# A fused attention and feed-forward block: the beginning ordered by need on all engines, identity transposes in four TensorE waits, the last two batches reordered, the last result in four transfers

## Chip, cores and metric

The kernel runs on one core of one Trainium2 chip. The metric is the device time in microseconds (us) of one execution. The kernel before takes 411.96 us, the median of three runs (411.71 to 413.07).

## What is computed

Sixteen batches of 1024 tokens by 256 channels go through layer norm, an attention of 16 heads whose weights come from a softmax over the heads, a residual sum, a second layer norm, a linear layer with a small pooled term, and a second residual sum. Cut to what matters:

```python
w = (layernorm(x) @ W_qkv.T)                    # to heads: B, 16, N, 16
w_normed = w / max(norm over tokens, 1e-12)
Pi = softmax(sum(w_normed**2, -1) * temp, axis=heads)
Pi_n = Pi / (sum over tokens of Pi + 1e-8)
dots = einsum('bhn,bhnd->bhd', Pi_n, w * w)
out = -(w * Pi) / (1 + dots)
x = x + out @ W_out.T + b_out
y = layernorm(x)
x = x + y @ weight.T + pooled(y) @ disha
```

## The kernel before

A batch is eight tiles of 128 tokens. Every fp32 product is made of three passes over parts of reduced mantissa: an operand is split into `_hi` (a rounding copy by ScalarE) and `_lo` (the rest, a subtraction on VectorE or GpSimd). The stages of a batch `b`, each with its engine:

- statistics of the tiles (`first_stats`, VectorE), their inverse deviation (`half_rstd`, GpSimd), `normalise` (ScalarE writes `xn`), eight transposes per half batch into `stage` (`stage_xn`, TensorE), `staged_hi` (ScalarE) and `staged_lo` (VectorE).
- `project_w(b, g)`, four groups of twelve products of 512 columns; group g goes to bank g % 3 of `acc`; `save_w` (ScalarE) writes the square and the copy out of it.
- `coefficient_step` (VectorE, four small steps) makes `coef` from the squares' sums. `logit_strips` and `logit_tokens` (TensorE) make the logits with `save_rows` (ScalarE) between them. The softmax is `softmax_top`, `softmax_shift`, `exponents` (ScalarE), `softmax_sum`, `softmax_inverse`, `softmax_scale`, `pi_high` (ScalarE), `softmax_low`.
- `pi_to_rows` (TensorE) transposes the weights, `save_pi_rows` and `own_rowsums` (ScalarE) copy them out, `spread_pi(b, c)` (TensorE) spreads them over one half c of the channels into `spread`, `head_totals` sums them.
- `attention_sums`, three `attention_hop` and `attention_u` (VectorE) give `u_ch` for one half c; there is one `spread`, so `spread_pi(b, 1)` waits for `attention_u(b, 0)`. `u_high` (ScalarE) and `split_u` (GpSimd or VectorE) split it.
- `project_y(b, k)`, four pairs of tiles, twelve products of 256 columns a pair; `residual` (VectorE) subtracts it from the input to give `x1`, after GpSimd has added the bias to the input (`add_bias`); `second_stats`, `half_rstd`, `stage_half` of `x1`, and the splits into `x1t_hi`, `x1t_lo`.
- `ffn(b, k)`, four pairs, `save_z` (ScalarE), `result` (GpSimd), and a transfer of the batch to memory by SyncE. For the last batch `last_result` (VectorE) does both.

The loop is a software pipeline. Step i does the projection of batch i, the attention of batch i-1 and the linear layer of batch i-2; the first two batches, and the last two, stand outside of it in an order written by hand. Each engine runs its own list, in the order of the code, and they meet at counting semaphores; a wait holds up all that stands behind it on its engine. TensorE's list begins with 44 transposes of the identity (`WARM`), whose output nobody reads. Steps 2 to 15 have TensorE's work in one fixed order.

In the code of before, the lists of the beginning are the plain calls ahead of `def step` in the blocks of `scalar`, `vector` and `tensor` and the function `first_steps` in that of `gpsimd`; the order of the end is the lines from `b, q = B - 1` (`vector`) and `b = B - 1` (`tensor`) on.

Of the kernel before, what the change touches and what calls it, by code (L numbers as in the profile page):

```python
# [37 lines left out]
P = 128  # L38
# [5 lines left out]
def preln_block(nc, x, w_qkv, temp, w_out, b_out, ffn_weight, disha, out):  # L44
# [22 lines left out]
    FIRST_ACT = 2  # L67

    with ExitStack() as ctx:
# [141 lines left out]
        u_lo_ready = sem("u_lo_ready")  # L211
        y_done = sem("y_done")
# [44 lines left out]
        def _(sp):  # L257
# [12 lines left out]
            def step(i, s):  # L270
# [31 lines left out]
            for q in range(2):  # L302
                sp.wait_ge(stored[q], 16 * (B // 2 + 1 + (q == (B - 1) % 2)))

        @block.gpsimd
        def _(pool):
# [97 lines left out]
            def first_steps():  # L404
# [17 lines left out]
                add_bias(2)  # L422
# [5 lines left out]
        def _(act):  # L428
# [30 lines left out]
            def u_high(b, c):  # L459
# [3 lines left out]
                nc.scalar.activation(u_hi[:, c], u_ch[:, c], ACT.Copy).then_inc(u_hi_ready, 1)  # L463

# [93 lines left out]
            normalise(3, 1, 3, 0)

            def step(i, s):  # L560

                sums = there(i - 2) and not last(i - 2)
                staged_hi(x1t_staged, 2 * (i - 2) + 1, half(x1t_hi, 0), x1t_hi_ready)
                if there(i):
                    save_w(i, s % 2, 0)
                    save_w(i, s % 2, 1)
                if last(i - 1):
# [3 lines left out]
                if there(i):  # L571
                    save_w(i, s % 2, 2)
                if there(i - 1) and not last(i - 1):
                    u_high(i - 1, 0)
                if there(i):
                    save_w(i, s % 2, 3)
                if there(i + 1):
# [3 lines left out]
                if there(i - 1):  # L581
# [25 lines left out]
        def _(dve):  # L607
# [11 lines left out]
            def centre_rows(raw, mean, negmean, chain, count, centred):  # L619

                nc.vector.tensor_reduce(mean[:], raw[:], AX.X, ALU.add).then_inc(chain, 1)
                dve.wait_ge(chain, count + 1)
                nc.vector.tensor_scalar(negmean[:], mean[:], -1.0 / D, None, ALU.mult).then_inc(chain, 1)
                dve.wait_ge(chain, count + 2)
                for c in range(CH):
                    nc.vector.tensor_scalar(raw[:, c], raw[:, c], negmean[:, c:c + 1], None,
                                            ALU.add).then_inc(centred, 1)

            def fold_weights():
# [10 lines left out]
                centre_rows(raw_f, f_mean, f_negmean, f_chain, CH, f_centred)  # L640
# [129 lines left out]

            def last_result():
# [121 lines left out]
            for t in range(HT, HT + 2):  # L893
                first_stats(2, 2, t)
            softmax_low(0)
            staged_lo(xt_hi_ready, 4, half(xt_lo, 1), half(xt_hi, 1), xt_lo_ready)
            for t in range(HT + 2, TILES):
                first_stats(2, 2, t)
            attention_sums(0, 0, 0)
            for n in range(3):  # L900
                attention_hop(0, 0, n)
            attention_u(0, 0, 0)
            for t in range(HT):
                first_stats(3, 3, t)
            attention_sums(0, 0, 1)
            coefficient_step(1, 1, 0)
            for n in range(3):
                attention_hop(0, 1, n)
                coefficient_step(1, 1, n + 1)
            attention_u(0, 0, 1)  # L910
            for t in range(HT, TILES - 1):
                first_stats(3, 3, t)
# [347 lines left out]
```

## Time and profile before

| | |
|---|---|
| median of three runs | 411.96 us (411.71 to 413.07) |
| profiled execution, its own time | 413.41 us |
| its span, first to last instruction | 411.7 us |
| mean granted TensorE clock | 0.983 of full |
| busy: TensorE, VectorE, ScalarE, GpSimd | 95%, 82%, 70%, 74% |
| moved | 17.76 MB in, 16.78 MB out |

The profile is of one execution. The timeline lists the instructions of an engine in order of time, like ones merged, with the idle time before them and what ended it; the windows give each engine's busy time and the granted TensorE clock of a stretch; the chain of waits leads back from the last instruction to what released each.

### The profile page before, as it was taken

Reading aid. Unit: us, or ns where it says so; the run is one execution under the profiler, and the core shown is the slowest. Engines: PE = TensorE matmul, PEld = TensorE weight load, DVE = VectorE, ACT = ScalarE, POOL = GpSimd, SP = SyncE. Lnnn points to the kernel's source line nnn. Section 1 sums busy time; section 2 is a strip of 40 time slices with the busy share of each in tenths; the row PEclk is TensorE's granted clock in tenths of the full one; section 3 lists DMA queues with packets and bytes.
Section 4 is the critical chain, followed back from the end, with each engine's and each line's share of the span. In section 5 each row is a group of like instructions: output and inputs, shape, how many; then the busy total and the mean of one; then the engine's idle time right before and its main releaser. Section 6 shows DMA issues by size and latency. Waiting matters only on the chain.

```text
span 411.7 us, 8236 instructions
## 1 busy us (share of the span) xinstructions
PE 392.0 (95%) x2980; PEld 357.5 (87%) x2980; DVE 337.0 (82%) x833; ACT 288.6 (70%) x633; POOL 304.5 (74%) x310
## 2 busy tenths in 40 slices
PE   8877799999999999999999999999999999998896
PEld 8655789989898999989898999989898999987785
DVE  5989598888888898888888898898888896777774
ACT  3685479695977869695977869696977869483430
POOL 2407768979697888979797888969797888764632
PEclk9998699999999999999999999999999999999899
DMA  7600020411305050411305050311405020202022
GB/s 264 224 18 1 2 102 2 157 50 77 129 2 206 2 204 2 147 60 65 140 2 206 0 206 0 142 65 51 156 2 204 2 103 2 103 2 102 2 102 103
DMA packets 6248, 35.07 MB, mean 85 GB/s; under 512 B 896, under 2 KB 1856, under 8 KB 2368
## 3 DMA queue, kind: packets, MB, share of 16 engines
q1 hardware_dynamic: 5856, 34.21, 22.2%
q8 instruction: 24, 0.39, 0.4%
q10 hardware_dynamic: 352, 0.33, 0.3%
q14 instruction: 16, 0.13, 0.1%
HBM read 17.76 MB, written 16.78 MB: 84 GB/s over the span
## 4 chain that ended last, share of the span: by engine, by line
PE 85%; DVE 8%; ACT 2%; issue 1%; DMA 1%; POOL 1%; DVEq 0%; ACTq 0%; SPq 0%; POOLq 0%
PE acc L1043 45%; PE acc L1032 19%; PE stage L994 12%; PE logit L1079 4%; PE spread L1105 3%; DVE ln_stats L680 2%; PE logit L994 1%; DVE xt_lo L611 1%; DMA x_tok<-in_L_attn_x_dram 1%; DVE x L792 1%; ACT w_sq L455 1%; DVE ln_stats L801 1%; DVE x1t_lo L611 1%; ACT xn L503 0%; POOL ln_rstd L357 0%
## 5 line engine op out<-in xcount | busy, mean ns | idle before, releaser
L339 POOL TENSOR_TENSOR x<-x,z_scaled 128x512 f32<-128x512 f32 x60 | 77.9, 1311 | 16.5 <-ACT z_scaled L473 16.5
L326 POOL TENSOR_TENSOR u_lo<-u_ch,u_hi 128x1024 fp32r<-128x1024 f32 x29 | 69.8, 2406 | 13.7 <-ACT u_hi L463 13.7
L331 POOL TENSOR_TENSOR x_tok<-x_tok,bias 128x2048 f32<-128x2048 f32 x16 | 73.7, 4611 | 0.0
L1043 PE MATMUL acc<-wo_hi,u_hi 128*128 128x256 f32 x256 | 55.1, 297 | 3.0 <-DVE u_lo L768 2.0
L445 ACT ACTIVATE x1t_hi<-stage 128x1024 fp32r<-128x1024 f32 x31 | 31.8, 1027 | 36.2 <-PE stage L994 36.1
L792 DVE TENSOR_TENSOR x<-x_tok,acc 128x512 f32<-128x512 f32 x64 | 42.2, 678 | 16.9 <-PE acc L1043 16.9
L1043 PE MATMUL acc<-wf_hi,x1t_hi 128*128 128x256 f32 x256 | 54.8, 296 | 0.1
L357 POOL TENSOR_TENSOR ln_rstd<-ln_var,neg_half 128x8 f32<-128x8 f32 (+1 forms) x32 | 51.5, 1610 | 2.5
L1043 PE MATMUL acc<-wo_hi,u_lo 128*128 128x256 f32 x256 | 52.4, 287 | 0.0
L1043 PE MATMUL acc<-wo_lo,u_hi 128*128 128x256 f32 x256 | 52.4, 287 | 0.0
L503 ACT ACTIVATE xn<-x_tok,ln_rstd 128x256 f32<-128x256 f32 x116 | 49.6, 508 | 3.7 <-POOL ln_rstd L357 3.6
L1043 PE MATMUL acc<-wf_hi,x1t_lo 128*128 128x256 f32 x256 | 51.9, 284 | 0.0
L1043 PE MATMUL acc<-wf_lo,x1t_hi 128*128 128x256 f32 x256 | 51.7, 284 | 0.0
L473 ACT ACTIVATE z_scaled<-acc,ln_rstd 128x256 f32<-128x256 f32 x120 | 48.6, 481 | 2.3 <-PE acc L1043 2.2
L801 DVE BATCH_NORM_STATS2 ln_stats<-x 128x6 f32<-128x256 f32 x128 | 49.2, 415 | 0.6
L740 DVE SCALAR_TENSOR_TENSOR w_sq<-w_sq,spread 128x1024 f32<-128x1024 f32 x32 | 39.0, 1218 | 12.0 <-PE spread L1105 11.8
L680 DVE BATCH_NORM_STATS2 ln_stats<-x_tok 128x6 f32<-128x256 f32 x128 | 44.8, 413 | 2.2 <-DMA x_tok<-in_L_attn_x_dram 2.2
L455 ACT ACTIVATE w_sq<-acc 128x512 f32<-128x512 f32 x64 | 38.2, 597 | 11.8 <-PE acc L1032 10.0
L611 DVE TENSOR_TENSOR xt_lo<-stage,xt_hi 128x1024 fp32r<-128x1024 f32 x32 | 39.0, 1219 | 8.6 <-ACT xt_hi L445 8.6
L611 DVE TENSOR_TENSOR x1t_lo<-stage,x1t_hi 128x1024 fp32r<-128x1024 f32 x31 | 37.9, 1222 | 9.0 <-ACT x1t_hi L445 9.0
L1043 PEld LDWEIGHTS acc<-wf_hi,x1t_hi 128*128 128x128 f32 x256 | 39.8, 191 | 6.3 <-issue 5.8
L1032 PE MATMUL acc<-xt_hi,wq_hi 128*128 128x512 f32 x128 | 42.9, 417 | 1.3 <-DVE wq_lo L615 1.2
(114 smaller groups left out, 903.9 us busy)
## 6 DMA issues: line engine op xcount, KB each, us to landing
x_tok<-in_L_attn_x_dram SPq DMA_DIRECT2D x15, 1024.0 KB, 5.6
out_dram<-x SPq DMA_DIRECT2D x15, 1024.0 KB, 4.2
x_tok<-in_L_attn_x_dram SPq DMA_DIRECT2D x2, 512.0 KB, 5.8
out_dram<-x SPq DMA_DIRECT2D x2, 512.0 KB, 2.6
raw_q<-in_L_attn_W_qkv_dram ACTq DMA_DIRECT2D x1, 256.0 KB, 5.5
raw_f<-in_L_ffn_weight_dram SPq DMA_DIRECT2D x1, 256.0 KB, 5.1
raw_o<-in_L_attn_W_out_dram SPq DMA_DIRECT2D x1, 256.0 KB, 5.4
bias<-in_L_attn_b_out_dram SPq DMA_DIRECT2D x1, 128.0 KB
```

The source lines that it names most:

```text
L326: nc.gpsimd.tensor_tensor(u_lo[:, c], u_ch[:, c], u_hi[:, c].bitcast(F32), ALU.subtract).then_inc(u_lo_ready, 1)
L331: nc.gpsimd.tensor_tensor(x_tok[:, slot], x_tok[:, slot], bias[:].unsqueeze(1).to_broadcast([P, TILES, D]), ALU.add).then_inc(biased, 1)
L339: nc.gpsimd.tensor_tensor(x1[:, q, pair], x1[:, q, pair], z_scaled[:, pair], ALU.add).then_inc(out_ready, 1)
L357: nc.gpsimd.tensor_tensor(ln["rstd"][:, q, ts], ln["var"][:, q, ts], neg_half[:, ts], ALU.pow).then_inc(rstd_ready, 1)
L473: ins = nc.scalar.activation(z_scaled[:, t], acc[:, (1 + k) % 3, j * D:(j + 1) * D], ACT.Copy, scale=ln2["rstd"][:, q, t:t + 1])
L503: ins = nc.scalar.activation(xn[:, t], x_tok[:, slot, t], ACT.Copy, scale=ln1["rstd"][:, q, t:t + 1])
L611: nc.vector.tensor_tensor(dst, src, hi.bitcast(F32), ALU.subtract).then_inc(done, 1)
L680: ins = nc.vector.bn_stats(ln1_stats[:, slot % 2, t], x_tok[:, slot, t])
L801: ins = nc.vector.bn_stats(ln2_stats[:, q, t], x1[:, q, t])
L994: return nc.tensor.transpose(dst, src, ident[0:n, 0:n])
L1032: ins = nc.tensor.matmul(acc[:, g % 3], w[:, d, chan], xt[:, d, cols], start=(n == 0 and d == 0), stop=(n == 2 and d == CH - 1))
L1043: ins = nc.tensor.matmul(acc[:, bank, j * D:(j + 1) * D], a[:, c, tok], w[:, c], start=(n == 0 and c == 0), stop=(n == 2 and c == CH - 1))
```

## The change

In the beginning (ahead of step 2, and in step 2):

- VectorE: the folding of the feed-forward weights stands ahead of the coefficients of batch 0, without its last part (`centre_f`), which comes behind them. `wf_lo` moves behind the softmax of batch 0. The statistics of batches 2 and 3 are spread out. The coefficients of batch 1 come behind the second half of the attention of batch 0, no longer between its steps. `split_u` of batch 0 is done in two halves of the tokens. `staged_lo` number 6 moves into step 2.
- ScalarE: `exponents(0)` ahead of `wf_hi`; the rows of the softmax weights ahead of `save_w(1, 1)`; `normalise(2)` behind the projection of batch 1 and `exponents(1)`; both halves of `normalise(3)` into step 2; `u_high` of the second half in two parts.
- GpSimd: `add_bias(0)` and `add_bias(1)` ahead of `split_u(0, 0)` and of `half_rstd` for batch 2; `add_bias(2)` ahead of `half_rstd` for batch 3.
- TensorE: `keep_busy`, 8, 4, 8 and 14 transposes of the identity, at four places; `spread_pi(0, 1)` ahead of the last group of `project_w(1)`; in step 2 the first group of the projection ahead of the transposes of `x1`, and the second transposes one group later.

At the end: `split_u(14, 1)` ahead of `softmax_top(15)`; `pi_to_rows(15)` after the first pair of `project_y(14)`; `stage_x1(14, 0)` ahead of the third pair; `attention_u(15, 0)` ahead of a residual; `residual(14, 3)` ahead of four statistics; the second half of `u` of batch 15 in two parts; the last batch's result in four transfers of a pair instead of two of half a batch.

TensorE after `project_w(1, 1)`, before (`pi_pair` and `pi_rows` are the softmax weights, `spread` their spread form, `ident` the identity):

```order
L994 MATMUL logit<-ident,pi_pair 128x128 x2
L1105 MATMUL spread<-pi_rows,widen 128x256 x4
L1112 MATMUL logit<-own_rows,widen_any 128x2
L1032 MATMUL acc<-xt_hi,wq_hi 128x512 x2
L1032 MATMUL acc<-xt_hi,wq_lo 128x512 x2
L1032 MATMUL acc<-xt_lo,wq_hi 128x512 x2
L1032 MATMUL acc<-xt_hi,wq_hi 128x512 x2
L1032 MATMUL acc<-xt_hi,wq_lo 128x512 x2
L1032 MATMUL acc<-xt_lo,wq_hi 128x512 x2
L1105 MATMUL spread<-pi_rows,widen 128x256 x4
L994 MATMUL stage<-ident,xn 128x128 x8
L1079 MATMUL logit<-w_sq,coef 32x256 x8
```

The same place after:

```order
L1043 MATMUL acc<-ident 128x128 x8
L1043 MATMUL logit<-ident,pi_pair 128x128 x2
L1043 MATMUL acc<-ident 128x128 x4
L1158 MATMUL spread<-pi_rows,widen 128x256 x4
L1165 MATMUL logit<-own_rows,widen_any 128x2
L1081 MATMUL acc<-xt_hi,wq_hi 128x512 x2
L1081 MATMUL acc<-xt_hi,wq_lo 128x512 x2
L1081 MATMUL acc<-xt_lo,wq_hi 128x512 x2
L1043 MATMUL acc<-ident 128x128 x8
L1158 MATMUL spread<-pi_rows,widen 128x256 x4
L1081 MATMUL acc<-xt_hi,wq_hi 128x512 x2
```

The second spreading stands ahead of the last group, identity transposes stand ahead of the waits (14 more ahead of `logit_strips(1)`), and the transposes of `xn` of batch 2 have gone from here to behind two pairs of `project_y(0)`.

VectorE at the end, from the sums of the first half of batch 15 on, before:

```order
L740 SCALAR_TENSOR_TENSOR w_sq,dots<-w_sq,spread 128x1024
L749 SCALAR_TENSOR_TENSOR attn_den<-logit,dots 128x1
L801 BN_STATS ln2_stats<-x1 128x6
L752 RECIPROCAL attn_inv<-attn_den 128x1
L801 BN_STATS ln2_stats<-x1 128x6
L754 SCALAR_TENSOR_TENSOR attn<-logit,attn_inv 128x1
L792 TENSOR_TENSOR x1<-x_tok,acc 128x512
L762 SCALAR_TENSOR_TENSOR u_ch<-w_ch,attn,spread 128x1024
L611 TENSOR_TENSOR x1t_lo<-stage,x1t_hi 128x2x512
L801 BN_STATS ln2_stats<-x1 128x6 x2
L792 TENSOR_TENSOR x1<-x_tok,acc 128x512
L801 BN_STATS ln2_stats<-x1 128x6 x2
```

And after:

```order
L761 SCALAR_TENSOR_TENSOR w_sq,dots<-w_sq,spread 128x1024
L770 SCALAR_TENSOR_TENSOR attn_den<-logit,dots 128x1
L832 BN_STATS ln2_stats<-x1 128x6
L773 RECIPROCAL attn_inv<-attn_den 128x1
L832 BN_STATS ln2_stats<-x1 128x6
L775 SCALAR_TENSOR_TENSOR attn<-logit,attn_inv 128x1
L783 SCALAR_TENSOR_TENSOR u_ch<-w_ch,attn,spread 128x1024
L823 TENSOR_TENSOR x1<-x_tok,acc 128x512
L633 TENSOR_TENSOR x1t_lo<-stage,x1t_hi 128x2x512
L823 TENSOR_TENSOR x1<-x_tok,acc 128x512
L832 BN_STATS ln2_stats<-x1 128x6 x4
```

`attention_u` has moved ahead of the residual of the third pair, and the residual of the fourth ahead of two statistics. The diff, cut to its core:

```diff
@@ sync, last batch
-                        for h in range(2):
-                            tiles = slice(h * HT, (h + 1) * HT)
-                            sp.wait_ge(out_ready, PAIRS * (b + 1) + (h + 1) * PAIRS // 2)
-                            sp.dma_start(out_dram[b, :, tiles], x1[:, s % 2, tiles]).then_inc(stored[s % 2], 16)
+                        for k in range(PAIRS):
+                            pair = slice(2 * k, 2 * k + 2)
+                            sp.wait_ge(out_ready, PAIRS * (b + 1) + k + 1)
+                            sp.dma_start(out_dram[b, :, pair], x1[:, s % 2, pair]).then_inc(stored[s % 2], 16)
@@ gpsimd, first_steps
+                pool.wait_ge(smalls_loaded, 16 * (CH + 1))
+                pool.wait_ge(f_centred, CH)
                 pool.wait_ge(xn_ready, 2)
+                pool.wait_ge(first_xn, 2)
+                add_bias(0)
+                pool.wait_ge(xn_ready, 4)
+                add_bias(1)
+                split_u(0, 0)
                 pool.wait_ge(stats1_ready, 3)
                 half_rstd(2, 0, ln1_stats, ln1, ln1_chain, rstd1_ready)
-                pool.wait_ge(smalls_loaded, 16 * (CH + 1))
-                add_bias(0)
-                split_u(0, 0)
-                pool.wait_ge(xn_ready, 4)
+                pool.wait_ge(xn_ready, 6)
+                add_bias(2)
                 pool.wait_ge(stats1_ready, 4)
                 half_rstd(3, 1, ln1_stats, ln1, ln1_chain, rstd1_ready)
-                add_bias(1)
-                pool.wait_ge(xn_ready, 6)
-                add_bias(2)
@@ scalar
+            def u_high_parts(b, c):
+                reach(act, y_done, PAIRS * b)
+                act.wait_ge(u_ready, CH * b + c + 1)
+                for h, done in ((0, u_part_hi), (1, u_hi_ready)):
+                    cols = slice(h * HALF, (h + 1) * HALF)
+                    nc.scalar.activation(u_hi[:, c, cols], u_ch[:, c, cols], ACT.Copy).then_inc(done, 1)
...
+            exponents(0)
             weight_hi(2, wf_hi[:], spread[:, 0:512], 2.0)
-            exponents(0)
             staged_hi(xt_staged, 4, half(xt_hi, 1), xt_hi_ready)
             pi_high(0)
-            save_w(1, 1, 1)
             save_pi_rows(0)
             own_rowsums(0)
+            save_w(1, 1, 1)
+            save_w(1, 1, 2)
+            u_high(0, 0)
+            save_w(1, 1, 3)
+            u_high_parts(0, 1)
+            save_rows(1)
+            exponents(1)
             normalise(2, 0, 2, 0)
...
@@ vector
             mask_temp()
+            fold_weights()
             for n in range(4):
                 coefficient_step(0, 0, n)
-            fold_weights()
+            centre_f()
...
+            first_stats(2, 2, 7)
+            for n in range(4):
+                coefficient_step(1, 1, n)
+            split_u_parts(0, 1)
...
             def softmax(i, s):
+                if last(i):
+                    split_u(i - 1, 1)
                 softmax_top(i)
                 softmax_shift(i)
-                if isinstance(i, int) and i == B - 1:
-                    split_u(i - 1, 1)
@@ tensor
+            def keep_busy(n, bank):
+                for k in range(n):
+                    transpose(acc[:, bank, k % HT * P:(k % HT + 1) * P], ident[:])
...
+            keep_busy(BEFORE_PI, 2)
             pi_to_rows(0)
+            keep_busy(BEFORE_SPREAD, 2)
             spread_pi(0, 0)
             head_totals(0)
             project_w(1, 2)
+            pe.wait_ge(w_saved, GROUPS + 1)
+            keep_busy(BEFORE_NEXT_SPREAD, 0)
+            spread_pi(0, 1)
             project_w(1, 3)
-            spread_pi(0, 1)
-            stage_xn(2, 0, xt_lo_ready, 4)
+            pe.wait_ge(w_saved, GROUPS + 2)
+            keep_busy(BEFORE_STRIPS, 1)
             logit_strips(1, 1)
             logit_tokens(1)
             project_y(0, 0)
             project_y(0, 1)
-            stage_xn(2, 1, xt_lo_ready, 5)
+            stage_xn(2, 0, xt_lo_ready, 4)
             project_y(0, 2)
             pi_to_rows(1)
             project_y(0, 3)
+            stage_xn(2, 1, xt_lo_ready, 5)
             spread_pi(1, 0)
             head_totals(1)
...
@@ tensor, the end
             project_y(b - 1, 0)
+            pi_to_rows(b)
             project_y(b - 1, 1)
-            pi_to_rows(b)
             spread_pi(b, 0)
             head_totals(b)
+            stage_x1(b - 1, 0)
             project_y(b - 1, 2)
-            stage_x1(b - 1, 0)
             project_y(b - 1, 3)
             spread_pi(b, 1)
```

## Rows read from the trace of the kernel before

**Rows 1.** The page: busy us, share of the span, instructions of TensorE.

```profile
PE 392.0 (95%) x2980; PEld 357.5 (87%) x2980; DVE 337.0 (82%) x833; ACT 288.6 (70%) x633; POOL 304.5 (74%) x310
```

**Rows 2.** Windows: stretch, its length, busy us (instructions), clock, DMA share, GB/s.

```profile
2.00:3.00 1.00, 1.00 (x7) 1.00 (x6) 0.89 (x5) 1.00 (x1) 0.00 (x1) 1.00 0.82 182
6.00:7.00 1.00, 1.00 (x12) 1.00 (x11) 0.88 (x3) 0.70 (x3) 0.00 (x0) 1.00 1.09 443
44.00:45.00 1.00, 1.00 (x5) 1.00 (x6) 1.00 (x2) 0.86 (x3) 0.00 (x0) 0.50 0.00 0
200.00:300.00 100.00, 100.00 (x790) 91.77 (x788) 85.85 (x216) 79.22 (x175) 83.89 (x82) 1.00 0.23 85
```

**Rows 3.** The chain of waits: start us, length us, engine, tile, line, instructions.

```profile
43.92 5.46 PE acc L1043 x24
71.94 2.87 PE acc L1043 x24
78.47 0.93 PE stage L994 x8
```

**Rows 4.** Timeline of TensorE, the beginning: start us, us, instruction, [idle before, releaser].

```profile
25.73 0.74 PE L1032 MATMUL acc<-xt_lo,wq_hi 128*128 128x512 f32 x2 [1.08 <-DVE xt_lo L611]
...
30.65 0.41 PE L994 MATMUL logit<-ident,pi_pair 128*128 128x128 f32 x2 [1.25 <-DVE pi_pair L732]
...
36.76 0.64 PE L1105 MATMUL spread<-pi_rows,widen 128*128 128x256 f32 x4
...
39.90 1.07 PE L1079 MATMUL logit<-w_sq,coef 128*32 128x256 f32 x16 [1.57 <-DVE coef L702]
...
43.92 0.77 PE L1043 MATMUL acc<-wo_hi,u_hi 128*128 128x256 f32 x2 [2.00 <-DVE u_lo L768]
...
62.39 0.64 PE L1105 MATMUL spread<-pi_rows,widen 128*128 128x256 f32 x4
...
71.70 0.48 PE L1043 MATMUL acc<-wo_hi,u_hi 128*128 128x256 f32 x2
```

**Rows 5.** Timeline of VectorE, the beginning.

```profile
22.22 0.75 DVE L636 TENSOR_TENSOR raw_f<-raw_f,spread 128x256 f32<-128x256 f32 x2
...
23.93 0.62 DVE L626 TENSOR_SCALAR raw_f<-raw_f,f_negmean 128x256 f32<-128x256 f32 x2
...
32.40 1.22 DVE L740 SCALAR_TENSOR_TENSOR w_sq<-w_sq,spread 128x1024 f32<-128x1024 f32 x1
...
39.76 1.28 DVE L762 SCALAR_TENSOR_TENSOR u_ch<-w_ch,attn,spread 128x1024 f32<-128x1024 f32 x1
```

**Rows 6.** Timeline of ScalarE, the beginning.

```profile
35.47 1.71 ACT L503 ACTIVATE xn<-x_tok,ln_rstd 128x256 f32<-128x256 f32 x4 [3.58 <-POOL ln_rstd L357]
```

**Rows 7.** Timeline of GpSimd, the beginning.

```profile
35.34 4.57 POOL L331 TENSOR_TENSOR x_tok<-x_tok,bias 128x2048 f32<-128x2048 f32 x1
```

**Rows 8.** Timeline of TensorE, the end.

```profile
373.01 0.47 PE L1043 MATMUL acc<-wo_hi,u_hi 128*128 128x256 f32 x2 [0.99 <-ACT z_scaled L473]
...
384.33 1.82 PE L994 MATMUL stage<-ident,x 128*128 128x128 f32 x8 [1.74 <-DVE x L792]
...
392.60 0.48 PE L1043 MATMUL acc<-wo_hi,u_hi 128*128 128x256 f32 x2
```

**Rows 9.** Timeline of VectorE, the end.

```profile
371.17 1.69 DVE L768 TENSOR_TENSOR u_lo<-u_ch,u_hi 128x1024 fp32r<-128x1024 f32 x1
...
379.93 0.68 DVE L792 TENSOR_TENSOR x<-x_tok,acc 128x512 f32<-128x512 f32 x1
...
388.76 1.28 DVE L762 SCALAR_TENSOR_TENSOR u_ch<-w_ch,attn,spread 128x1024 f32<-128x1024 f32 x1
...
391.23 1.23 DVE L768 TENSOR_TENSOR u_lo<-u_ch,u_hi 128x1024 fp32r<-128x1024 f32 x1 [1.19 <-ACT u_hi L463]
```

**Rows 10.** DMA issues: target, source, engine, count, KB each, median us to landing.

```profile
out_dram<-x SPq DMA_DIRECT2D x15, 1024.0 KB, 4.2
...
out_dram<-x SPq DMA_DIRECT2D x2, 512.0 KB, 2.6
```

More of the change, by code:

```diff
@@ L570, in step @@
                           spread_halves if last(i - 2) else stage[:])
-                if there(i):
+                if there(i) and i > 2:
                     save_w(i, s % 2, 2)
@@ L576, in step @@
                     save_w(i, s % 2, 3)
+                if i == 2:
+                    normalise(i + 1, (s + 1) % 2, (s + 1) % RING, 0)
                 if there(i + 1):
@@ L580, in step @@
                     save_z(i - 2, s % 2, 0)
-                if there(i - 1):
+                if last(i - 1):
+                    u_high_parts(i - 1, 1)
+                elif there(i - 1):
                     u_high(i - 1, 1)
@@ L892, in _ @@
             softmax_scale(0)
-            for t in range(HT, HT + 2):
-                first_stats(2, 2, t)
+            weight_lo(2, wf_lo[:], wf_hi[:], spread[:, 0:512], 2.0)
             softmax_low(0)
             staged_lo(xt_hi_ready, 4, half(xt_lo, 1), half(xt_hi, 1), xt_lo_ready)
-            for t in range(HT + 2, TILES):
-                first_stats(2, 2, t)
             attention_sums(0, 0, 0)
-            for n in range(3):
-                attention_hop(0, 0, n)
+            attention_hop(0, 0, 0)
@@ L902, in _ @@
+            first_stats(2, 2, 3)
+            attention_hop(0, 0, 1)
+            attention_hop(0, 0, 2)
             attention_u(0, 0, 0)
-            for t in range(HT):
-                first_stats(3, 3, t)
[L905 to L912, printed above, removed]
@@ L913, in _ @@
-            split_u(0, 1)
-            staged_lo(xt_hi_ready, 5, half(xt_lo, 0), half(xt_hi, 0), xt_lo_ready)
-            first_stats(3, 3, TILES - 1)
-            softmax(1, 1)
-            residuals(1, 1, 1)
+            first_stats(2, 2, 4)
+            first_stats(2, 2, 5)
+            attention_sums(0, 0, 1)
+            attention_hop(0, 1, 0)
+            first_stats(2, 2, 6)
+            attention_hop(0, 1, 1)
+            attention_hop(0, 1, 2)
+            attention_u(0, 0, 1)
+            first_stats(2, 2, 7)
@@ new lines, in _ @@
+            for n in range(4):
+                coefficient_step(1, 1, n)
+            split_u_parts(0, 1)
+            for t in range(3):
+                first_stats(3, 3, t)
+            softmax(1, 1)
+            residual(0, 0, 0)
+            residual(0, 0, 1)
+            softmax_low(1)
+            second_stats(0, 0, 0)
+            second_stats(0, 0, 1)
+            staged_lo(xt_hi_ready, 5, half(xt_lo, 0), half(xt_hi, 0), xt_lo_ready)
+            residual(0, 0, 2)
+            second_stats(0, 0, 2)
@@ L919, in step @@
+            second_stats(0, 0, 3)
+            residual(0, 0, 3)
+            first_stats(3, 3, 3)
             def step(i, s):
                 attention_sums(i - 1, (s - 1) % 2, 0)
-                staged_lo(x1t_hi_ready, 2 * (i - 2) + 1, half(x1t_lo, 0), half(x1t_hi, 0), x1t_lo_ready)
+                if i == 2:
+                    staged_lo(xt_hi_ready, 6, half(xt_lo, 1), half(xt_hi, 1), xt_lo_ready)
+                else:
+                    staged_lo(x1t_hi_ready, 2 * (i - 2) + 1, half(x1t_lo, 0), half(x1t_hi, 0), x1t_lo_ready)
@@ L928, in step @@
                 attention_u(i - 1, (s - 1) % 2, 0)
+                if i == 2:
+                    for t in range(HT, TILES):
+                        first_stats(3, 3, t)
+                    staged_lo(x1t_hi_ready, 1, half(x1t_lo, 0), half(x1t_hi, 0), x1t_lo_ready)
                 staged_lo(x1t_hi_ready, 2 * (i - 2) + 2, half(x1t_lo, 1), half(x1t_hi, 1), x1t_lo_ready)
@@ L968, in _ @@
             attention_hop(b, 0, 2)
+            attention_u(b, q, 0)
             residual(b - 1, (b - 1) % RING, 2)
-            attention_u(b, q, 0)
             staged_lo(x1t_hi_ready, 2 * (b - 1) + 1, half(x1t_lo, 0), half(x1t_hi, 0), x1t_lo_ready)
-            for t in (4, 5):
+            residual(b - 1, (b - 1) % RING, 3)
+            for t in range(HT, TILES):
                 second_stats(b - 1, 1 - q, t)
-            x1_pair(b - 1, 3)
             attention_sums(b, q, 1)
@@ L980, in _ @@
             attention_u(b, q, 1)
-            split_u(b, 1)
+            split_u_parts(b, 1)
             for k in range(PAIRS - 1):
@@ L1068, in project_y @@
                     reach(pe, x1_ready, PAIRS * b + 1)
-                if k == 0:
+                parted = b == 0 or last(b)
+                if k == 0 and parted:
+                    pe.wait_ge(u_part_lo, 1 + last(b))
+                    pe.wait_ge(u_lo_ready, CH * b + 1)
+                elif k == 0 or (k == PAIRS // 2 and parted):
                     reach(pe, u_lo_ready, CH * (b + 1))
```

66 lines of the change are left out of this document (38 added, 28 removed).

## The prediction

> **What bounds the kernel now.** The page comes first: TensorE is busy 95% of the span [rows 1], but such a share is a mean over stages, so the windows come next. From 200 to 300 us TensorE is busy 100.00 of 100 us at the full clock [rows 2]. What lies between about 55 and 371 us is TensorE's own work in one order, which the change leaves alone. A gain can only come from the beginning and the end. There the timeline of TensorE shows waits: 1.08, 1.25, 1.57 and 2.00 us in the beginning [rows 4], 0.99 and 1.74 us at the end [rows 8]. The second thing to see is the clock: at 44 us the granted clock is 0.50 [rows 2], that is 1.2 instead of 2.4 GHz, right behind the wait of 2.00 us. The 24 products of `project_y(0, 0)` and `(0, 1)` take 5.46 us there, and 2.87 us one batch later [rows 3]: this spell costs 2.6 us. The same happens at 384.33, where eight transposes take 1.82 us behind a wait of 1.74 us [rows 8], against 0.93 us [rows 3].
>
> **The beginning, step by step.** I replay each engine's new list from the durations of the rows.
>
> - *Weights folded first.* Before, VectorE folds from 22.22 on and centres until 24.55 [rows 5], and then makes `xt_lo`, for which TensorE waits until 25.73 [rows 4]. Folding and mean (22.22 to 23.93, 1.7 us) now fall into VectorE's wait for the squares; the coefficients come 0.1 us later; only the centring (0.62) remains ahead of `xt_lo`. TensorE goes on at 24.7: -1.0 us.
> - *Softmax of batch 0.* `exponents(0)` no longer stands behind `wf_hi`, and `wf_lo` not inside the softmax; the weights are ready near 28.9. Eight identity transposes (0.93 us [rows 3]) stand ahead from 28.5, so `pi_to_rows` starts at 29.3 instead of 30.65: they cost 0.4 us, and the gain is 1.3. `spread_pi(0, 0)` keeps it, and VectorE's sums start at 31.1 instead of 32.40 [rows 5].
> - *The second spreading ahead of `project_w(1, 3)`.* It needs `u` of the first half, ready 3.1 us after the sums begin, and 0.3 more for one statistic in between: 34.5 instead of 36.76 [rows 4], -2.2. TensorE idles some 1.1 us ahead of it, with eight transposes covering the rest.
> - *Coefficients of batch 1.* `u` of the second half starts at 37.3 instead of 39.76 [rows 5], but the coefficients, which lay between its steps, now follow it: 1.3 for `u`, 0.3 for a statistic, 1.0 for the four steps. `logit_strips(1)` starts at 39.9, as before [rows 4]. The 14 transposes end near 38, and some 2 us of idle time follow.
> - *`project_y(0, 0)`.* `split_u` in halves behind the coefficients ends at 41.0, the logits' transposes at 41.5: start at 41.6 instead of 43.92 [rows 4], -2.3.
> - *What is queued behind GpSimd's bias adds.* Two of 4.57 us [rows 7] stand ahead of the inverse deviation of batch 2, whose statistics are ready at 39.0: `normalise(2)` starts at 42.8 instead of 35.47 [rows 6]. It is needed for `stage_xn(2, 0)` behind two pairs of `project_y`, at 44.5: hidden, by 0.1 us, if the clock is full.
> - *New waits in step 2.* The transposes of `x1` wait for `xt_lo` number 6, which VectorE now makes behind the attention sums (1.4 us idle near 52), and those of the second half for `x1t_lo` behind four statistics (1.3 us near 57). `spread_pi(1, 1)` comes at 60.2 instead of 62.39 [rows 4]. ScalarE then has two `normalise` (1.71 each [rows 6]) in a row ahead of `save_z`, `u_high` and `save_rows`; TensorE waits 0.15 us for the rows and 0.7 us for `xt_lo`. `project_y(1, 0)` starts at 70.4 instead of 71.70 [rows 4].
>
> With a full clock the beginning is worth -1.3 us. But the idle times at 33.4 (1.1) and 38 (2.0), with strips and 0.5 more idle behind, are like those that stood ahead of the fall before. If the clock is low through `project_y(0)`, up to 2.2 us come back, and since step 2's waits stay, the beginning is then 0.9 slower; a shorter spell leaves about -0.1.
>
> **Do identity transposes hold the clock?** Between 2 and 3 us TensorE does 7 instructions, between 6 and 7 us 12, and there is nothing but identity transposes [rows 2]: their pace nearly doubled while they ran alone, so they count. The Trainium skill (TensorE: Matmul & The Clock Gate, Part 4: PE-mode transpose) says that transposes do not count as TensorE work in the way that lets the full clock in. By that rule the four fillings would be worth nothing, and the sum would be that of the long spell. The trace speaks against it here.
>
> **The end.** `split_u(14, 1)` (1.69 us, 1.23 without GpSimd's sums beside it [rows 9]) falls into VectorE's idle time ahead of the logits, so `project_y(14, 0)` starts at 371.9 instead of 373.01 [rows 8], at 0.1 us for the softmax. `pi_to_rows(15)` now comes after one pair, and `spread_pi(15, 0)` 1.7 us earlier. `attention_u(15, 0)` no longer stands behind a residual of 0.68 [rows 9]; the residual of the fourth pair starts at 381.2, and `stage_x1(14, 1)` at 382.0 instead of 384.33 [rows 8]: -2.3. VectorE then makes the second `u` of batch 15 at 386.3 instead of 388.76 [rows 9]. `u_high` and `split_u` in two parts let the first half be ready 0.6 earlier, but ScalarE does `save_z(14, 1)` behind both parts, and `project_y(15, 0)` needs that bank: start near 389.9 instead of 392.60 [rows 8], -2.7, a low clock at 382 or not, since VectorE sets the pace there. From there on the order is the old one, so the gain stays whole. Last, the transfer behind the last pair is 256 KB instead of 512: 1024 KB take 4.2 us and 512 KB 2.6 [rows 10], 1.6 for the doubling; halving once more saves up to 0.8. More and smaller pieces could eat it, so the bounds are 0 and 0.8; I take 0.5. The end gives -3.2 us, between -2.0 and -3.7.
>
> **The rivals.**
>
> 1. *Short spell or none of weight (forecast):* beginning -0.1, end -3.2. The profiled execution took 413.41 us, 1.45 above the median, 1.7 of it outside of its span of 411.7; I apply the difference to the median: 411.96 - 3.3 = 408.7. Chance 0.40.
> 2. *The fillings work:* -1.3 - 3.2 = -4.5, 407.5. For it: the transposes at 6 us. Against: 2 us of idle are left. Chance 0.24.
> 3. *Long spell:* +0.9 - 3.2 = -2.3, 409.7. For it: before, the clock stayed low for all of `project_y(0, 0)` and `(0, 1)`. By the skill's rule on transposes this would be the case. Chance 0.16.
> 4. *Long spell, and the end gives only its lower bound* (the transfers nothing, ScalarE's `save_z` late): +0.9 - 2.0 = -1.1, 410.9; the edits trade waits for waits and the kernel hardly changes. Chance 0.08, two thirds of it within 0.3%.
> 5. *It doesn't do what it says:* the first waits are filled, but step 2's new ones give all back, and the end's chain runs through ScalarE as before: 411.7. Chance 0.05.
> 6. *Slower:* the new waits in step 2 (1.4 and 1.3 us within 7 us) bring the clock down again, twice, each for 1.5 to 2.6 us: 0.9 + 3.0 to 5.2, less 3.2, is +0.7 to +2.9, middle 413.8. It decides from the second fall on; with one it is still about even. For it: waits of 1.7 to 2.0 us were followed by a fall. Against: the wait of 1.57 at 39.90 was not, at once. Chance 0.07.
>
> **How the numbers follow.** A measurement of this kernel tells about 0.3%, 1.24 us, from no change: faster is below 410.7, slower above 413.2. Cases 1 to 3 and a third of 4 are faster: 0.83. The rest of 4, case 5 and a part of 6 are the same: 0.12. The rest of 6 is slower: 0.05. The range takes in cases 1 to 3 with the bounds of the end: 407.0 to 410.7.
>
> **What would show it.** In the profile after: `xt_lo` of batch 1 releases TensorE near 24.7; `spread_pi(0, 1)` near 34.5; `logit_strips(1)` still near 39.9; `project_y(0, 0)` near 41.6, its 24 products in 2.9 us (case 2) or up to 5.5 (case 3); two waits of over 1 us in step 2; `project_y(1, 0)` at 70.4 to 72.6; no wait ahead of `project_y(14, 0)`; from the start of `project_y(1, 0)` to that of `project_y(14, 0)` as long as before less 1.1 us; 2.7 us less to `project_y(15, 0)`; a last transfer under 2.6 us. The prediction is wrong if the clock is low in step 2, or if an engine's list behind a moved step is late where I took it as hidden: above all ScalarE at 57 to 68 us, and GpSimd's bias adds.

## The result and the profile after

| | before | after |
|---|---|---|
| median of 11 runs each | 412.21 us (411.57 to 413.77) | 408.58 us (408.43 to 410.55) |
| profiled execution, its own time | 413.41 us | 410.37 us |
| its span | 411.7 us | 408.6 us |
| its mean granted TensorE clock | 0.983 | 0.994 |

The ratio is 0.9922, with a 95% interval of 0.9904 to 0.9939: 0.8% faster, at the forecast of 408.7. The eleven runs of after stand in two groups. Seven take 408.43 to 408.74 us at a mean clock of 0.998 to 1.000, four (the profiled one among them) 410.34 to 410.55 at 0.994. The profiled one has a spell of low clock in the beginning; that the other three have the same is read from their equal mean clock.

TensorE's timeline of after, the beginning (columns as in [rows 4]; `acc<-ident` are the fillings, that is the identity transposes of `keep_busy`; L1132 is `logit_strips`, L1092 makes the products of `project_y`):

```profile
20.92 1.04 PE L1043 MATMUL stage<-ident,xn 128*128 128x128 f32 x8
...
25.26 0.73 PE L1081 MATMUL acc<-xt_lo,wq_hi 128*128 128x512 f32 x2
...
29.85 0.38 PE L1043 MATMUL logit<-ident,pi_pair 128*128 128x128 f32 x2
...
34.94 0.74 PE L1158 MATMUL spread<-pi_rows,widen 128*128 128x256 f32 x4 [0.95 <-DVE u_ch L783]
...
36.91 1.69 PE L1043 MATMUL acc<-ident 128*128 128x128 f32 x14
40.34 1.07 PE L1132 MATMUL logit<-w_sq,coef 128*32 128x256 f32 x16 [1.74 <-DVE coef L723]
...
42.26 0.78 PE L1092 MATMUL acc<-wo_hi,u_hi 128*128 128x256 f32 x2
...
54.47 1.06 PE L1043 MATMUL stage<-ident,x 128*128 128x128 f32 x8 [0.94 <-DVE xt_lo L633]
...
59.50 1.09 PE L1043 MATMUL stage<-ident,x 128*128 128x128 f32 x8 [1.21 <-DVE x1t_lo L633]
...
71.11 1.06 PE L1043 MATMUL stage<-ident,xn 128*128 128x128 f32 x8 [0.40 <-DVE xt_lo L633]
71.93 0.48 PE L1092 MATMUL acc<-wo_hi,u_hi 128*128 128x256 f32 x2
...
74.89 0.38 PE L1043 MATMUL logit<-ident,pi_pair 128*128 128x128 f32 x2
```

The first thing to see is the first row: `stage_xn(1, 0)` starts at 20.92, and at 20.31 before. The first and the last of these rows, in TensorE's timeline of before:

```profile
20.31 1.03 PE L994 MATMUL stage<-ident,xn 128*128 128x128 f32 x8
...
74.65 0.38 PE L994 MATMUL logit<-ident,pi_pair 128*128 128x128 f32 x2
```

The change touches nothing ahead of that start; over all profiled executions with the same opening it starts between 19.95 and 21.03. In the earliest and the latest of them, fill_more and best (both told of below), VectorE's first instruction on the input starts at 5.76, so the input is not what differs. The 44 warming transposes are: their pace doubles at another time. TensorE's timeline and the window from 6 to 7 us of fill_more, and then of best:

```profile
1.65 6.45 PE L1043 MATMUL spread<-ident 128*128 128x128 f32 x44 [1.65 <-POOL ident L318]
...
6.00:7.00 1.00, 1.00 (x12) 1.00 (x11) 1.00 (x4) 0.85 (x4) 0.00 (x0) 1.00 1.08 421
```

```profile
1.65 7.97 PE L1043 MATMUL spread<-ident 128*128 128x128 f32 x44 [1.65 <-POOL ident L318]
...
6.00:7.00 1.00, 1.00 (x6) 1.00 (x5) 1.00 (x4) 0.85 (x4) 0.00 (x0) 1.00 1.10 415
```

Two profiles are therefore compared by differences between marks (the starts of named instructions) within each: from `stage_xn(1, 0)` to `pi_to_rows(2)`, and from there to the end of the span. The waits of 1.08 and 1.25 us in [rows 4] are gone; that ahead of the strips is still there (1.74 behind the 14 transposes), that ahead of `project_y(0, 0)` is gone, and one of 0.95 stands ahead of `spread_pi(0, 1)`. Step 2 has the new waits.

The windows of after (columns as in [rows 2]):

```profile
41.00:42.00 1.00, 0.49 (x9) 0.08 (x2) 1.00 (x3) 0.39 (x1) 0.88 (x2) 0.82 0.00 0
43.00:44.00 1.00, 1.00 (x7) 1.00 (x6) 0.62 (x3) 0.70 (x3) 0.28 (x1) 0.50 0.00 0
45.00:46.00 1.00, 1.00 (x10) 1.00 (x10) 0.69 (x1) 0.37 (x2) 0.00 (x0) 0.98 0.00 0
```

The clock falls to 1.2 GHz within the 42nd microsecond, behind the strips' wait, and is back at 45; before, it was 0.50 from 43 to 50. The chain of waits of after shows what that costs, beside the 5.46 of [rows 3]:

```profile
42.61 4.01 PE acc L1092 x24
72.17 2.88 PE acc L1092 x24
```

TensorE's timeline of after, the end:

```profile
372.10 0.40 PE L1092 MATMUL acc<-wo_hi,u_hi 128*128 128x256 f32 x2
...
382.24 1.06 PE L1043 MATMUL stage<-ident,x 128*128 128x128 f32 x8 [1.43 <-DVE x L823]
...
389.72 0.48 PE L1092 MATMUL acc<-wo_hi,u_hi 128*128 128x256 f32 x2 [0.27 <-ACT z_scaled L486]
```

`project_y(14, 0)` starts without a wait; the eight transposes at 382.24 run in 1.06 us, at the full clock, where before they took 1.82 [rows 8].

The balance, in us, of the profiled executions of all kernels that are told of here. A span is read to 0.1 us, so the second column is good to that. The clock also falls behind TensorE's last product, where nothing waits for TensorE any more (in lo_first it is 0.81 from 404 to 405 us and 0.50 from there on); that fall is left out of the last column, and it is why a mean clock of 0.998 can go with no spell:

| | `stage_xn(1, 0)` to `pi_to_rows(2)` | `pi_to_rows(2)` to end of span | stretches at low clock |
|---|---|---|---|
| before | 54.34 | 337.05 | 32.9 to 36.3, 43.1 to 50, 384.5 to 387.9 |
| after | 53.97 | 333.7 | 41.6 to 45 |
| begin_only | 52.70 | 336.25 | none |
| end_only | 54.04 | 333.7 | 32 to 35.4, 42.2 to 49 |
| no_fill | 53.59 | 333.7 | 40.8 to 44.2 |
| fill_more | 52.69 | 333.76 | none |
| lo_first | 52.23 | 333.72 | none |
| split_back | 52.70 | 334.66 | none |
| u_whole | 52.72 | 334.27 | none |
| two_transfers | 52.70 | 333.95 | none |
| no_warm | 53.95 | 333.7 | 43.7 to 47.1 |
| best | 52.25 | 333.8 | none |

### The profile page after: what moved, and what is told of

The parts are those of the page before. It is cut to its first block, busy times and chain, and to the rows that moved or that the text cites. A ratio compares the mean times of both kernels' runs of the same rounds, so it can differ in the third digit from the quotient of the medians.

```text
span 408.6 us, 8314 instructions
## 1 busy us (share of the span) xinstructions
PE 392.1 (96%) x3014; PEld 357.8 (88%) x3014; DVE 337.7 (83%) x835; ACT 288.7 (71%) x635; POOL 305.3 (75%) x310
## 4 chain that ended last, share of the span: by engine, by line
PE 86%; DVE 8%; ACT 3%; issue 2%; POOL 0%; DVEq 0%; POOLq 0%; ACTq 0%
PE acc L1092 43%; PE acc L1081 18%; PE stage L1043 13%; PE logit L1132 4%; PE spread L1158 3%; PE spread L1043 2%; PE logit L1043 2%; DVE xt_lo L633 1%; DVE ln_stats L701 1%; DVE u_ch L783 1%; DVE x L823 1%; ACT xn L516 1%; ACT xt_hi L450 1%; PE acc L1043 1%; DVE x1t_lo L633 1%
## 5 line engine op out<-in xcount | busy, mean ns | idle before, releaser
L1092 PE MATMUL acc<-wo_hi,u_hi 128*128 128x256 f32 x256 | 54.7, 295 | 0.3 <-ACT z_scaled L486 0.3
L1092 PE MATMUL acc<-wf_hi,x1t_hi 128*128 128x256 f32 x256 | 54.4, 294 | 0.2
L1092 PE MATMUL acc<-wo_hi,u_lo 128*128 128x256 f32 x256 | 52.0, 285 | 0.0
L1092 PE MATMUL acc<-wo_lo,u_hi 128*128 128x256 f32 x256 | 51.9, 285 | 0.0
L1092 PE MATMUL acc<-wf_hi,x1t_lo 128*128 128x256 f32 x256 | 51.6, 283 | 0.0
L1092 PE MATMUL acc<-wf_lo,x1t_hi 128*128 128x256 f32 x256 | 51.4, 282 | 0.0
L1092 PEld LDWEIGHTS acc<-wf_hi,x1t_hi 128*128 128x128 f32 x256 | 39.3, 189 | 6.6 <-issue 5.8
```

The costliest lines, as they stand in the source:

```text
L1092: ins = nc.tensor.matmul(acc[:, bank, j * D:(j + 1) * D], a[:, c, tok], w[:, c], start=(n == 0 and c == 0), stop=(n == 2 and c == CH - 1))
```

## The experiments

**The beginning alone, and the end alone.** `begin_only` is the changed kernel with the end's order and transfers of before; `end_only` the kernel before with the end and the four transfers of the change.

> The beginning of the changed kernel with the end of the kernel before (order, halves of u, two transfers). By my theory nearly all of the gain is the end's: the trace after puts the first project_y of the loop (step 2) within 0.4 us of before once the later start of that execution is taken off, so this kernel is 0.2 to 0.8 us faster than before, 411.4 to 412.0. The rival, that the fillings and the new beginning carry half of the gain or more, gives 1.5 us or more: 410.7 or less.

> The beginning of the kernel before with the new end and the four transfers. My theory: 3.0 to 3.4 us less than before, about 409.0. The rival with half of the gain in the beginning: 410.5. If the two parts add up, the gains of this kernel and of the one with the new beginning alone sum to 3.6.

Measured: begin_only 411.44 us (411.24 to 411.88), ratio 0.9979 [0.9967, 0.9990]; end_only 409.79 (409.40 to 410.24), 0.9939 [0.9921, 0.9956]. The two gains, 0.2% and 0.6%, add up to the whole 0.8% within their intervals, and about three quarters come from the end. begin_only met its number; end_only came out 0.8 us above its expectation. A part of it lies outside the span: end_only, begin_only and u_whole take 2.0 to 2.1 us there, the others 1.7 to 1.8, and I don't know why. By the spans at the middle of the runs end_only gains 2.7 us (407.7 beside 410.4 for before) and begin_only 1.1 (409.3); after's middle span is 406.8, 3.6 less.

begin_only also prices the low clock at 384, which it has not, though its order and its wait there are those of before. TensorE's timeline of begin_only:

```profile
382.93 1.06 PE L1041 MATMUL stage<-ident,x 128*128 128x128 f32 x8 [1.74 <-DVE x L821]
...
390.45 0.47 PE L1090 MATMUL acc<-wo_hi,u_hi 128*128 128x256 f32 x2 [0.72 <-DVE u_lo L787]
```

From the first to the second row are 7.52 us; in before 8.27 (384.33 to 392.60 [rows 8]). VectorE's timelines tell the way, of before and then of begin_only:

```profile
387.24 1.22 DVE L611 TENSOR_TENSOR x1t_lo<-stage,x1t_hi 128x1024 fp32r<-128x1024 f32 x1 [0.95 <-ACT x1t_hi L445]
```

```profile
385.09 1.22 DVE L631 TENSOR_TENSOR x1t_lo<-stage,x1t_hi 128x1024 fp32r<-128x1024 f32 x1 [0.19 <-ACT x1t_hi L450]
```

`x1t_lo` stands ahead of the second `u` on VectorE, and `x1t_hi` behind the slow transposes: VectorE waits 0.95 us for it, and 0.19 at the full clock. The difference of 0.76 is what reaches `project_y(15, 0)`.

**No fillings, and more of them.** The first new line is that of no_fill, the second that of fill_more.

```diff
-    BEFORE_PI, BEFORE_SPREAD, BEFORE_NEXT_SPREAD, BEFORE_STRIPS = 8, 4, 8, 14
+    BEFORE_PI, BEFORE_SPREAD, BEFORE_NEXT_SPREAD, BEFORE_STRIPS = 0, 0, 0, 0
+    BEFORE_PI, BEFORE_SPREAD, BEFORE_NEXT_SPREAD, BEFORE_STRIPS = 8, 4, 16, 30
```

> The changed kernel with none of the four groups of identity transposes. If identity transposes hold the clock (as their pace in the first 7 us says), the granted clock falls near 33 us as in the kernel before, project_w(1, 3) takes 2.5 instead of 1.4 us, and the kernel is 0.5 to 2 us slower than the changed one: 409.1 to 410.6. If they don't count, as the Trainium skill's page on TensorE has it for transposes, the clock is the same with and without them and the kernel is equal or up to 0.4 us faster, since eight transposes no longer stand ahead of pi_to_rows: 408.2 to 408.6.

> The changed kernel with 16 instead of 8 and 30 instead of 14 identity transposes in the third and fourth group, so that the idle 0.95 and 1.74 us ahead of spread_pi(0, 1) and of logit_strips(1) are filled. If transposes hold the clock, the low spell at 42 to 45 us is gone or rarer, the 24 products of project_y(0) take 2.9 us in the profile, and the median is 408.5 or up to 0.5 less. If they don't count, the low spell stays in the same share of the executions (four of eleven near 410.4) and the median is within 0.3 of the changed kernel's.

Measured: no_fill 409.67 us (409.35 to 410.47), ratio 0.9939; fill_more 408.71 (408.15 to 408.90), 0.9911 [0.9894, 0.9928]. All six runs of no_fill have a mean clock of 0.990 to 0.996, all six of fill_more 0.999 or more. With the change's own fillings (after and every kernel here that has them beside the change's beginning) 44 of 51 runs have 0.998 or more. So the fillings decide between some spell in every run and none in most. The place came out otherwise than expected: the clock of no_fill does not fall near 33 us but at 40.8, behind a wait of 3.32 us ahead of the strips, where the profiled execution of after has its spell too:

```profile
39.65 1.07 PE L1132 MATMUL logit<-w_sq,coef 128*32 128x256 f32 x16 [3.32 <-DVE coef L723]
```

That the larger fillings do better than the change's is not shown: the median of fill_more is 0.13 us above that of after, and six of six runs at 0.998 or more, beside 44 of 51, are too few to tell. The windows from 41 to 42 and 43 to 44 us, of no_fill and then of fill_more:

```profile
41.00:42.00 1.00, 0.79 (x4) 0.79 (x5) 0.80 (x4) 0.16 (x1) 1.00 (x1) 0.50 0.00 0
43.00:44.00 1.00, 1.00 (x6) 1.00 (x6) 0.70 (x3) 1.00 (x3) 0.00 (x0) 0.50 0.03 8
```

```profile
41.00:42.00 1.00, 1.00 (x9) 1.00 (x10) 0.96 (x4) 0.00 (x0) 1.00 (x1) 1.00 0.00 0
43.00:44.00 1.00, 1.00 (x11) 1.00 (x9) 0.82 (x2) 1.00 (x3) 0.00 (x0) 1.00 0.03 8
```

The two kernels differ only in what TensorE does in its waits. The price of the fillings is small: `pi_to_rows(0)` starts 8.93 us behind `stage_xn(1, 0)` in after and 8.51 in no_fill, 0.42 later, as forecast. In the balance, where after and no_fill both have one short spell, the fillings cost 0.38.

**No warming at the start.** The same question without a neighbour: `WARM, WARM_AGAIN = 0, 0` for 44 and 10.

> The changed kernel without the 44 and 10 identity transposes at its very start (their output is read by nobody). If identity transposes count as work for the clock: TensorE, idle until the first weights are there at 9.3, transposes and does its first products at the low clock, so the eight transposes of xn take 1.8 us instead of 1.0 and the first 12 products about double; stage_xn(1, 0) starts 1 to 3 us later than 20.9 and the median is 409.6 to 411.6. If transposes do not count (the rule of the Trainium skill, TensorE: Matmul & The Clock Gate, Part 4: PE-mode transpose), leaving them out changes nothing: 408.6, and stage_xn(1, 0) near 20.9.

Measured: 410.76 us (410.28 to 412.38), ratio 0.9940 [0.9917, 0.9963], with 412.86 for the kernel before beside it. This is 2.2 us above after and within the 409.6 to 411.6 expected. The ratio makes it only 0.7, but against a before with more low clock than elsewhere: five of its seven runs are at 0.983, beside nine of the 29 others. Like with like, the three runs of no_warm at 0.999 or more take 410.28 to 410.79 us and the seven of after without a spell 408.43 to 408.74; the fourth, 412.38, is the profiled one and has a spell at 43.7 besides. The marks say the same. TensorE's timeline of no_warm:

```profile
10.48 1.94 PE L1043 MATMUL stage<-ident,xn 128*128 128x128 f32 x8 [0.62 <-ACT xn L534]
...
14.62 1.05 PE L1081 MATMUL acc<-xt_hi,wq_lo 128*128 128x512 f32 x2
...
19.74 0.66 PE L1081 MATMUL acc<-xt_lo,wq_hi 128*128 128x512 f32 x2
...
22.98 1.03 PE L1043 MATMUL stage<-ident,xn 128*128 128x128 f32 x8
```

And of after, which has nothing but identity transposes ahead of them, apart from six transposes of weights:

```profile
11.29 1.04 PE L1043 MATMUL stage<-ident,xn 128*128 128x128 f32 x8
...
14.06 0.63 PE L1081 MATMUL acc<-xt_hi,wq_lo 128*128 128x512 f32 x2
```

Eight transposes take 1.94 us instead of 1.04, a pair of products 1.05 instead of 0.63 until 19.7, and `stage_xn(1, 0)` starts at 22.98, 1.95 us above the latest start of a kernel with the warming. In after, transposes alone had brought the full pace.

**The new wait of step 2 taken away.** In `lo_first` VectorE makes `x1t_lo` of batch 0 ahead of four statistics.

```diff
                 if i == 2:
+                    staged_lo(x1t_hi_ready, 1, half(x1t_lo, 0), half(x1t_hi, 0), x1t_lo_ready)
                     for t in range(HT, TILES):
                         first_stats(3, 3, t)
-                    staged_lo(x1t_hi_ready, 1, half(x1t_lo, 0), half(x1t_hi, 0), x1t_lo_ready)
```

> The changed kernel with x1t_lo number 1 ahead of the four statistics of batch 3 in step 2. TensorE waits there for 1.21 us in the profile after, and VectorE has the input of this step 1.3 us earlier. My theory: the wait goes, nothing else is late at once, since half_rstd(3) may come 1.2 us later before ScalarE needs it, and pi_to_rows(2) comes 0.9 to 1.2 us earlier: 407.5. The rival: GpSimd's list (half_rstd(3), half_rstd of batch 0, two split_u) is the next bound and takes it back ahead of project_y(1, 0): no change, 408.5.

Measured: 408.07 us (407.94 to 408.44), ratio 0.9901 [0.9881, 0.9922]; by the balance the beginning is 0.47 us shorter (52.23 beside 52.70), not the 0.9 to 1.2 expected. TensorE's waits in step 2 of lo_first:

```profile
52.64 1.06 PE L1043 MATMUL stage<-ident,x 128*128 128x128 f32 x8 [0.96 <-DVE xt_lo L633]
...
62.51 1.09 PE L1043 MATMUL stage<-ident,xn 128*128 128x128 f32 x8 [0.32 <-ACT xn L516]
68.30 1.06 PE L1043 MATMUL stage<-ident,xn 128*128 128x128 f32 x8 [0.39 <-DVE xt_lo L633]
69.63 0.47 PE L1092 MATMUL acc<-wo_hi,u_hi 128*128 128x256 f32 x2 [0.27 <-POOL u_lo L329]
```

The wait of 1.21 is gone, and the second and fourth of these, 0.59 together, take part of its place: ScalarE's second `normalise` in a row, and GpSimd's `u_lo`. Neither is in after. Of the wait's 1.21 us, 0.47 were to be had by this edit.

**The parts of the end, undone one by one.** `split_back` moves `split_u(14, 1)` back behind `softmax_shift(15)`; `u_whole` does `u_high` and `split_u` of the last half in one piece; `two_transfers` sends the last batch in two halves.

> The changed kernel with split_u(14, 1) back behind the first two steps of the softmax of batch 15. Before, this wait of TensorE was 0.99 us. My theory: project_y(14, 0) starts 1.0 us later, pi_to_rows(15) stands right behind it and all of the end follows: 1.0 slower than the changed kernel, 409.6. The rival: the end is set by VectorE from the second residual on, and part of the shift is hidden: 0.3 or less.

> The changed kernel with u_high and split_u of the second half of batch 15 in one piece each. ScalarE's save_z(14, 1) stands behind u_high either way and released project_y(15, 0) after (0.27 us of wait). My theory: the halves bring little; split_u in one piece starts 0.5 us later and ends within 0.3 us of before: 0 to 0.5 us slower, 408.6 to 409.1. The rival, that the halves carry 0.6 us or more of the end's gain: 409.2 or more.

> The changed kernel with its last result in two transfers of half a batch. The prediction had 0.5 us for the four transfers, between 0 and 0.8. In the two profiles the span goes on for 3.13 us behind the end of VectorE's last sum before and 2.9 us after, so I expect 0.2 us slower than the changed kernel, not to be told from it in the times; the stretch from the last sum to the end of the span is 3.1 us. By the rival, that halving the last transfer halves its part above the fixed time, it is 0.8 slower: 409.4.

Measured: split_back 409.68 us, ratio 0.9945 [0.9925, 0.9964]; u_whole 409.57, 0.9935 [0.9914, 0.9956]; two_transfers 408.88, 0.9918 [0.9899, 0.9938]. By the balance they cost 0.96, 0.57 and some 0.2 us. split_back and two_transfers came as expected. u_whole did not: 0 to 0.5 us were expected and its median is 1.0 above after, as the rival had it; 0.57 of it is in the span, and 0.3 more lies outside, as in end_only. In split_back the old wait is back:

```profile
371.70 0.48 PE L1092 MATMUL acc<-wo_hi,u_hi 128*128 128x256 f32 x2 [0.98 <-ACT z_scaled L486]
```

and in u_whole TensorE waits longer, for VectorE:

```profile
388.70 0.47 PE L1090 MATMUL acc<-wo_hi,u_hi 128*128 128x256 f32 x2 [0.85 <-DVE u_lo L787]
```

The page of after on its transfers stands beside [rows 10]:

```profile
out_dram<-x SPq DMA_DIRECT2D x15, 1024.0 KB, 4.2
...
out_dram<-x SPq DMA_DIRECT2D x4, 256.0 KB, 2.5
```

1024 KB take 4.2 us, 512 KB 2.6, and 256 KB 2.5: the second halving saves 0.1 of the median landing time, not 0.8.

**Both improvements together.** `best` has the edit of lo_first and the numbers of fill_more.

> Both edits that helped: in step 2 the low parts of x1 of batch 0 ahead of the four statistics, and fillings of 8, 4, 16 and 30 identity transposes. Theory: they act at different places and add, and with every wait of the beginning filled no execution gets the low clock at 41 to 45: 407.5 to 408.1, no run of it above 409. Rival: the fillings change nothing in the median and the two groups of times, 2 us apart, have another cause: some of the runs then stand about 2 us above the rest, near 410.

Measured: 408.62 us (408.06 to 408.84), ratio 0.9890 [0.9870, 0.9910] to the before of 412.86, the one with five of seven runs at 0.983. It misses the forecast of 407.5 to 408.1. All four runs are at a clock of 0.999 or more, none near 410, so no second group. But the edits don't add: the beginning takes 52.25 us, as in lo_first (52.23), whose profile had no low clock either. At most the larger fillings are an insurance, and the ten runs with them, all without a spell, are too few to show it beside 44 of 51. What its profile has against lo_first's is a start 0.68 us later (21.03 beside 20.35), behind 44 warming transposes that take 7.97 us instead of 6.76. The ratios of best, lo_first and fill_more can't be told apart, nor from after's 0.9922.

## Why the prediction held, point by point

*What bounds the kernel, and where a gain can lie:* right. From `project_y(1, 0)` to `project_y(14, 0)` before took 301.31 us (71.70 to 373.01) and after 300.17 (71.93 to 372.10): 1.14 less, forecast 1.1.

*The beginning's marks.* With the start moved by 0.61, the forecast has the weights' wait end at 25.3, `pi_to_rows` at 29.9, the second spreading at 35.1, the strips at 40.5, `project_y(0, 0)` at 42.2; measured 25.26, 29.85, 34.94, 40.34, 42.26. Replaying each engine's list from measured durations held within 0.2 us over 20 us. What the working took no account of is that the start itself moves from one execution to the next. `normalise(2)` behind the bias adds was hidden as forecast: `stage_xn(2, 0)` starts at 46.45 without a wait.

*Step 2.* The two waits were forecast as 1.4 and 1.3 us and measured 0.94 and 1.21; the 0.7 for `xt_lo` measured 0.40, and the 0.15 for the rows did not occur. **This term of the sum was mis-sized:** the beginning at a full clock is worth -1.64 us (52.70 against 54.34), not -1.3.

*The clock.* The profiled execution had the short spell of case 1: the balance gives -0.37, forecast -0.1. But seven of eleven runs had no spell. There the mechanism of case 2 was at work, to which I gave 0.24, and not the likeliest case. No_fill and no_warm show that identity transposes help to bring and to hold the full clock: 44 of 51 runs with the fillings are at 0.998 or more, none of the six without. The Trainium skill (TensorE: Matmul & The Clock Gate, Part 4: PE-mode transpose) says that transposes do not count as TensorE work in this way; for these transposes of fp32 the measurement is the opposite, and it decides. Why seven of the 51 are below that all the same stays open. One reading of the prediction mixes two views: the eight slow transposes take 1.82 us in the timeline, and at the full clock 1.06 there; the 0.93 is their share of the chain of waits.

*Why the number came out all the same.* **The step that failed is the transfer from profile to median.** The profiled execution of before took 413.41 us at a clock of 0.983, and I subtracted its gain from a median of 411.96, as if 1.45 were a constant offset. In the 36 runs of before that stand beside the experiments, the 14 above 412.5 us are all at 0.983, the 22 below it at 0.988 to 0.996: the median execution has less low clock to give back than the profiled one. Case 2's own sum, -1.3 and -3.2 from 413.41, is 408.9 as an execution's time, beside 408.43 to 408.74 of the seven runs; set against the median it read 407.5, and would have counted the low clock twice. Case 1 set against the median gave 408.7, near the right number by an execution that was not the typical one: that part is luck. From profile to profile the balance gives -3.7 us, the later start takes 0.6 of it back, and the spans differ by 3.1, beside the 3.3 of case 1.

*The end.* `project_y(14, 0)` without its wait: right, and split_back gives its price, 0.96. `stage_x1(14, 1)`, counted from `pi_to_rows(2)`, comes 2.33 us earlier, forecast 2.3. `project_y(15, 0)` comes 3.12 earlier (314.83 against 317.95), forecast 2.7. **The failing step is the sentence that a low clock at 382 does not matter since VectorE sets the pace:** VectorE waits for ScalarE, and ScalarE for the transposes, and in the order of before that is worth 0.76 us when the spell is gone. Against begin_only, which has no spell, the order alone gives 2.37. That ScalarE does `save_z(14, 1)` behind both parts and TensorE waits for it was right (0.27 behind `z_scaled`). *The transfers* were forecast at 0.5 and are worth 0.2. In all the end gives -3.35, forecast -3.2: the transfers' shortfall and the clock's share nearly cancel.

*The rivals.* Long spells did not occur in after, so cases 3 and 4 fall; case 5 falls with the balance. The slower case needed two falls of the clock in step 2; its waits of 0.94 and 1.21 us were followed by none in any of the profiles.

## What to carry to other kernels

Work out what a reordering is worth by replaying each engine's list from the profile's durations, but take differences between marks within one execution, since the start floats by a microsecond. Before setting a profile's gain against a median, look at the granted clock of the profile and of the runs: if the profiled execution is one with a low spell, its gain contains a part that the median does not have. A ratio needs the same look at the runs of before that stand beside it. Follow a slow stretch of TensorE through the copies behind it before saying that another engine hides it, and fill a wait of TensorE ahead of dense products with work on ready operands if it would cost a few tenths and the clock falls there.

## What the hardware showed that I had not expected

- Identity transposes in four waits (34 in all, 0.42 us on the path) make a run without a spell the common case (44 of 51 instead of none of six). Of the 2 us between the two groups of after the balance gives 1.27 to the spell (53.97 and 52.70). A late start, 20.92 in the profiled execution of the upper group, would fit the rest, but no other run of the two groups has a profile.
- The low pace at the start does not appear in the granted clock. The window of no_warm in which six transposes instead of twelve are done reads 1.00 there, and after's stands behind it:

```profile
11.00:12.00 1.00, 1.00 (x6) 1.00 (x5) 0.90 (x7) 0.00 (x0) 0.00 (x0) 1.00 0.27 93
```

```profile
11.00:12.00 1.00, 1.00 (x12) 1.00 (x10) 0.93 (x5) 0.07 (x1) 0.00 (x0) 1.00 0.30 69
```

- The same wait is not always followed by a fall: a wait of 1.74 us stands ahead of `stage_x1(14, 1)` in before and in begin_only, and the clock fell behind it in before alone.
- How long the warming transposes take differs between executions with the same opening and the same arrival of the input (6.45 and 7.97 us), and `stage_xn(1, 0)` starts 1.08 us earlier in the one than in the other.
- Half of `u_lo` on VectorE is not always half the price. In after, the first piece of 512 columns takes 1.36 us, beside an add of GpSimd, and the second 0.68; one piece of 1024 took 1.23 before [rows 9], and 1.47 in u_whole. Nevertheless the pieces gain 0.57 us, since the first is needed first. GpSimd's timeline of after, and then VectorE's:

```profile
387.78 1.29 POOL L342 TENSOR_TENSOR x<-x,z_scaled 128x512 f32<-128x512 f32 x1 [0.95 <-ACT z_scaled L486]
```

```profile
388.26 1.36 DVE L799 TENSOR_TENSOR u_lo<-u_ch,u_hi 128x512 fp32r<-128x512 f32 x1 [0.82 <-ACT u_hi L476]
...
389.54 0.68 DVE L799 TENSOR_TENSOR u_lo<-u_ch,u_hi 128x512 fp32r<-128x512 f32 x1
```

- A last transfer of 256 KB lands hardly sooner than one of 512 (2.5 and 2.6 us).
